# Gate and up products of a gated feed-forward by Strassen's seven products

**Profiler page.** How to read it: one execution, slowest core, us unless ns; L and a number is a source line. 1 busy time by engine, 2 the same in 40 slices (tenths; PEclk the granted TensorE clock), 3 DMA queues, 4 the chain that set the end, 5 groups by cost and what they waited for, 6 DMA issues and landing times.

```text
span 2602.3 us, 33115 instructions; the slowest of 8 cores (2562.6 to 2602.3 us)
## 1 busy us (share of the span) xinstructions
PE 2429.6 (93%) x10560; PEld 1113.3 (43%) x10560; DVE 1249.9 (48%) x1948; ACT 749.8 (29%) x1789; POOL 53.0 (2%) x31
## 2 busy tenths in 40 slices
PE   8999988878888887769999999999999999999998
PEld 3444433433444433334444444444444444444443
DVE  1132256756766775745334444444444444444424
ACT  0143255545555654421211111111111111111124
POOL 0000000000000001110000000000000000000002
PEclk9999999999999999979999999999999999999999
DMA  9655467778968779984653333444333344433323
GB/s 294 230 138 176 121 143 145 152 139 161 173 140 165 151 148 202 185 190 139 198 215 146 146 146 149 163 164 156 146 146 146 147 162 164 159 146 146 146 113 130
DMA packets 428168, 417.89 MB, mean 161 GB/s; under 512 B 364768, under 2 KB 365024, under 8 KB 396384
## 3 DMA queue, kind: packets, MB, share of 16 engines
q1 hardware_dynamic: 393728, 331.35, 43.7%
q10 hardware_dynamic: 34272, 84.43, 12.1%
HBM read 319.23 MB, written 8.39 MB: 126 GB/s over the span
## 4 chain that ended last, share of the span: by engine, by line
PE 77%; DMA 8%; DVE 6%; SPq 5%; issue 3%; ACT 1%; ACTq 0%; DVEq 0%
PE ps L858 34%; PE ps L836 17%; PE ps L393 8%; DMA pt<-pr 8%; SPq L684 4%; PE ps L467 4%; PE ps L383 4%; PE ps L702 4%; DVE nst L495 3%; PE ps L451 3%; PE ps L432 2%; DVE pr L538 1%; PE ps L431 1%; ACT pr L568 0%; DVE qh L262 0%
## 5 line engine op out<-in xcount | busy, mean ns | idle before, releaser
L858 PE MATMUL ps<-yT,w 128*128 128x512 f16 x4096 | 895.2, 379 | 2.1 <-DMA yT<-ybuf 2.1
L858 PEld LDWEIGHTS ps<-yT,w 128*128 128x128 f16 x4096 | 401.2, 98 | 486.8 <-issue 4.7
L495 DVE TENSOR_REDUCE nst<-ps 128x1 f32<-128x1024 f32 (+1 forms) x320 | 356.5, 1115 | 224.5 <-PE ps L432 223.1
L836 PE MATMUL ps<-wd,gated 128*128 128x512 f16 x2048 | 451.3, 379 | 1.1 <-DVE gated L927 1.1
L568 ACT ACTIVATE pr<-ps,nst 128x1024 f16<-128x1024 f32 (+1 forms) x320 | 329.3, 1029 | 375.4 <-DVE nst L495 373.1
L467 PE MATMUL ps<-wqh,xqr 128*128 128x512 f32 x768 | 399.7, 613 | 4.4 <-DMA xqr<-xqt 4.4
L927 DVE TENSOR_TENSOR gated<-gsil,ps 128x512 f16<-128x512 f16 x128 | 88.1, 688 | 651.7 <-PE ps L858 648.2
L882 ACT ACTIVATE gsil<-ps 128x512 f16<-128x512 f32 x128 | 76.3, 597 | 1072.3 <-PE ps L858 1072.3
L937 DVE SCALAR_TENSOR_TENSOR f<-ps,f 128x512 f32<-128x512 f32 x448 | 309.4, 692 | 77.6 <-DVE f L937 55.8
L836 PEld LDWEIGHTS ps<-wd,gated 128*128 128x128 f16 x2048 | 200.3, 98 | 243.0 <-issue 1.6
L451 PE MATMUL ps<-pt,kvt 128*128 128x256 f16 (+3 forms) x1152 | 154.9, 279 | 94.4 <-DMA pt<-pr 90.0
(11 more groups left out here) (69 smaller groups left out, 812.3 us busy)
## 6 DMA issues: line engine op xcount, KB each, us to landing
fst<-wg SPq DMA_DIRECT2D x64, 1024.0 KB, 7.1
fst<-wu SPq DMA_DIRECT2D x64, 1024.0 KB, 9.1
fst<-wd SPq DMA_DIRECT2D x64, 1024.0 KB, 4.9
xqr<-xqt ACTq DMA_DIRECT2D x96, 256.0 KB, 3.3
stg<-xT ACTq DMA_DIRECT2D x20, 1024.0 KB, 7.0
wost<-wo ACTq DMA_DIRECT2D x64, 256.0 KB, 4.4
stg<-xT SPq DMA_DIRECT2D x12, 1024.0 KB, 11.1
wqh<-wq ACTq DMA_DIRECT2D x48, 256.0 KB, 4.6
```

The costliest lines, as they stand in the source:

```text
L495: VE.tensor_reduce(n1, sm, axis=AX, op=OP.min).then_inc(mn, 1)
L836: i = TE.matmul(ps[:, 4 + do, :], gatedT[t % 8][:, 128 * tt:128 * (tt + 1)], wd16[t % 8][:, 512 * do:512 * (do + 1)], start=(j == 0), stop ...
L858: i = TE.matmul(ps[:, bank + n % 2, :], w16[(2 * t + k) % 4][:, c, :], yT[:, c, 512 * h:512 * (h + 1)], start=(c == 0), stop=(c == 15))
```

**Timings so far.**

| | before |
|---|---|
| median of 3 runs (lowest, highest) | 2599.08 us (2595.69, 2599.26) |
| profiled execution, its own time | 2603.46 us |
| its span in the trace, slowest core | 2602.3 us |
| spans of the 8 cores | 2562.6 to 2602.3 us |
| mean granted TensorE clock, slowest core | 0.982 |
| PE busy | 2429.6 us (93%) |
| VectorE busy | 1249.9 us (48%) |
| ScalarE busy | 749.8 us (29%) |
| GpSimd busy | 53.0 us (2%) |
| gate and up matmuls (line 858) | 4,096, 895.2 us busy |
| down matmuls (line 836) | 2,048, 451.3 us busy |

**Computes.**

```python
# x: [2, 4096, 2048]; 16 query heads, 4 key/value heads of 128; hidden 8192
x = layernorm(x + (attention(x) @ Wo + x))
gate = einsum('bsd,hd->bsh', x, w_gate)
up = einsum('bsd,hd->bsh', x, w_up)
ffn = einsum('bsh,dh->bsd', silu(gate) * up, w_down)
x = layernorm(x + ffn)
```

**Modification.** Two 128-row tiles of one weight matrix, the two halves of the 2,048 features and the two 128-row tiles of a pair of row tiles form a 2x2 by 2x2 block product. It is done with seven products instead of eight. The seven left factors (sums and differences of weight blocks, cast to float16) are made by ScalarE, VectorE and GpSimd; the seven right factors (sums and differences of normalized rows) are made once in the Wo stage and transposed by DMA. The results are combined in four PSUM banks with partial sums in `dif` and `zcp`. A unit `n` of the new loop is one pair of hidden tiles of gate (even) or up (odd), 64 units in all. Down groups have four matmuls throughout and stand between the products. Weight staging has four buffers instead of six. The host lays out the down weights differently and `jnk` moves.

```diff
+    yrow = [at(f"yrow{i}", [128, 1024], F16, (208 + 2 * i) * KB) for i in range(4)]
+    ylast = [at(f"ylast{i}", [128, 1024], F16, 2 * i * KB) for i in range(7)]
+    yT = [at(f"yT{i}", [128, 8, 512], F16, o * KB)
+          for i, o in enumerate((32, 40, 48, 56, 128, 136, 144))]
     f = at("f", [128, NT, D], F32, 152 * KB)
...
+    fst = [at(f"fst{i}", [128, 2048], F32, o * KB) for i, o in enumerate((96, 104, 64, 72))]
+    lw = [[at(f"lw{n}_{i}", [128, 8, 128], F16, (o + 2 * i) * KB) for i in range(7)]
+          for n, o in enumerate((80, 0))]
+    dif = at("dif", [128, 512], F32, 14 * KB)
+    zcp = at("zcp", [128, 512], F32, 94 * KB)
+    gsil = [at(f"gsil{i}", [128, 512], F16, (28 + i) * KB) for i in range(4)]
+    wd16 = [at(f"wd16_{i}", [128, 4, 512], F16, o * KB) for i, o in enumerate((16, 20, 24, 80, 84))]
...
+    def y_out(g, i):
+        o = 7 * (g // 2) + i
+        return yrow[o % 4] if g < 6 else ylast[i]
+    def y_ready(Q, g, i):
+        Q.wait_ge(y_f, 2 * g + 1 if i == 0 else 2 * g + 2)
+        o = 7 * (g // 2) + i
+        if g >= 6:
+            Q.wait_ge(woB_free, 1)
+        elif o >= 4:
+            Q.wait_ge(y_tr[o % 4], 16 * (o // 4))
...
+            y_ready(SE, g, 0 if g % 2 == 0 else 2)
+            if g % 2 == 0:
+                SE.copy(y_out(g, 0)[:], f[:, g, 0:1024]).then_inc(t_a, 1)
+            else:
+                SE.copy(y_out(g, 2)[:], f[:, g, 1024:2048]).then_inc(t_a, 1)
...
+            if g == 0:
+                VE.wait_ge(pv_mm, NQ)
+            if g % 2 == 0:
+                y_ready(VE, g, 1)
+                VE.tensor_tensor(y_out(g, 1)[:], f[:, g, 1024:2048], f[:, g, 0:1024],
+                                 op=OP.subtract).then_inc(t_v, 1)
+            else:
+                y_ready(VE, g, 3)
+                VE.tensor_tensor(y_out(g, 3)[:], f[:, g - 1, 0:1024], f[:, g, 1024:2048],
+                                 op=OP.add).then_inc(t_v, 1)
+                y_ready(VE, g, 4)
+                VE.tensor_tensor(y_out(g, 4)[:], f[:, g, 0:1024], f[:, g, 1024:2048],
+                                 op=OP.subtract).then_inc(t_v, 1)
+    def gpsimd_y(g):
+        y_ready(GP, g, 5)
+        GP.tensor_tensor(y_out(g, 5)[:], f[:, g - 1, 1024:2048], f[:, g, 1024:2048],
+                         op=OP.add).then_inc(t_g, 1)
+        y_ready(GP, g, 6)
+        GP.tensor_tensor(y_out(g, 6)[:], f[:, g - 1, 0:1024], f[:, g, 0:1024],
+                         op=OP.add).then_inc(t_g, 1)
+    def gpsimd_wo():
+        for g in (1, 3, 5):
+            gpsimd_y(g)
...
+    NMAT = 64
+    X, Y, Z, W = 0, 1, 2, 3
+    Y_OF = {2: 0, 4: 1, 5: 2, 1: 3, 3: 4, 7: 5, 6: 6}
+    def order(n):
+        return (4, 2, 5, 1, 3, 7, 6) if n == 0 else (4, 5, 2, 1, 3, 7, 6)
+    def done(n, i):
+        return 7 * n + order(n).index(i) + 1
+    def w_of(n, i):
+        return lw[n % 2][i - 1]
+    PIECE = [(n, k) for n in range(4) for k in range(2)]
+    for n in range(4, NMAT):
+        PIECE += [(-1, n - 4), (n, 0), (n, 1)]
+    PIECE += [(-1, w) for w in range(NMAT - 4, NMAT)]
+    number = {p: i for i, p in enumerate(PIECE)}
+    def landed(Q, p):
+        i = number[p]
+        Q.wait_ge(w_in[i % 4], 16 * (i // 4 + 1) + (48 if i % 4 >= 2 else 0))
+        return fst[i % 4]
+    def a_of(n):
+        a, b = fst[number[n, 0] % 4], fst[number[n, 1] % 4]
+        return a[:, 0:1024], a[:, 1024:2048], b[:, 0:1024], b[:, 1024:2048]
+    def place_free(Q, n):
+        if n == 0:
+            Q.wait_ge(wo_b, 32)
+        elif n == 1:
+            for i in range(7):
+                Q.wait_ge(yl_tr[i], 16)
         else:
...
+            Q.wait_ge(m_mm, 7 * (n - 1))
...
+        def free(i):
+            n, k = PIECE[i]
+            if n < 0:
+                SY.wait_ge(c_d, k + 1)
+            else:
+                SY.wait_ge(l_a, 2 * n + 2)
+                SY.wait_ge(l_v, count_v(n, 2))
+                SY.wait_ge(l_g, count_g(n, 6))
+        def transposes(a, sums):
+            for i in sums:
+                if i in (0, 2):
+                    SY.wait_ge(t_a, 2 * a + 1 + i // 2)
+                elif i in (1, 3, 4):
+                    SY.wait_ge(t_v, 3 * a + {1: 1, 3: 2, 4: 3}[i])
+                else:
+                    SY.wait_ge(t_g, 2 * a + i - 4)
+                o = 7 * a + i
+                SY.dma_start_transpose(yT[i][:, :, 128 * a:128 * (a + 1)], y_out(2 * a, i)[:]
+                                       ).then_inc(y_tr[o % 4] if a < 3 else yl_tr[i], 16)
         SY.wait_ge(wo_c, 16)
+        SY.wait_ge(pv_mm, NQ)
+        for a in range(3):
+            transposes(a, range(7))
+        for i in range(4):
+            SY.wait_ge(y_tr[i], 16 * (6 if i == 0 else 5))
+        SY.dma_start(f[:, 7, :], xq_d[ROW[7]]).then_inc(xf_in[7], 16)
+        SY.wait_ge(woB_free, 1)
         load(0)
         load(1)
...
+        transposes(3, (1, 0))
+        SY.wait_ge(wo_b, 32)
         load(2)
         load(3)
...
+        transposes(3, (2, 3, 4, 5, 6))
+        for i in range(4, len(PIECE)):
...
+    def down(n):
+        e = n // 32
+        tt, do = (n % 8, n % 32 // 8) if e < 15 else (n % 32 // 4, n % 4)
+        w = wd_slot(4 * e + do)
+        if n >= 4:
+            TE.wait_ge(f_add, n - 3)
+        for j in range(4):
+            c0 = 512 * (tt % 2) + 128 * (tt // 2)
+            i = TE.matmul(ps[:, 4 + n % 4, :], gatedT[4 * (e % 2) + j][:, c0:c0 + 128],
+                          w[:, j, :], start=(j == 0), stop=(j == 3))
+        i.then_inc(d_mm, 1)
+    def wd_slot(w):
+        return wd16[w % 3 if w < 60 else (0, 1, 3, 4)[w - 60]]
     def tensor_ffn():
...
+        TE.wait_ge(r_ev, 28)
+        for i in range(4):
+            TE.wait_ge(y_tr[i], 16 * (6 if i == 0 else 5))
+        for n in range(NMAT):
+            p, up = n // 2, n % 2
+            def read(q):
+                if n:
+                    TE.wait_ge((gated, silu)[up], 4 * ((n - 1) // 2) + q + 1)
+            for step, i in enumerate(order(n)):
+                if n == 0:
+                    TE.wait_ge(yl_tr[Y_OF[i]], 16)
+                bank, first = {1: (Z, True), 2: (Y, False), 3: (X, False), 4: (Y, True),
+                               5: (X, True), 6: (W, True), 7: (Z, False)}[i]
+                if i == 4:
+                    TE.wait_ge(l_a, 2 * n + 1)
+                    read(0)
+                    if n:
+                        TE.wait_ge(e_ok, n)
+                elif i == 5:
+                    TE.wait_ge(l_v, count_v(n, 5))
+                    read(1)
+                    if n:
+                        TE.wait_ge(g_ok, n)
+                elif i == 2:
+                    TE.wait_ge(m4_cp, n + 1)
+                    if n:
+                        TE.wait_ge(l_v, count_v(n, 2))
                     else:
...
+                        TE.wait_ge(l_g, count_g(0, 2))
+                elif i == 1:
+                    TE.wait_ge(l_g, count_g(n, 1))
+                    read(2)
+                elif i == 3:
+                    TE.wait_ge(d_ok, n + 1)
+                    TE.wait_ge(l_a, 2 * n + 2)
+                elif i == 7:
+                    TE.wait_ge(z_sv, n + 1)
+                    TE.wait_ge(l_g, count_g(n, 7))
+                else:
+                    TE.wait_ge(l_g, count_g(n, 6))
+                    read(3)
+                for c in range(8):
+                    mm = TE.matmul(ps[:, bank, :], w_of(n, i)[:, c, :], yT[Y_OF[i]][:, c, :],
+                                   start=(first and c == 0), stop=(c == 7),
+                                   skip_group_check=not first)
+                mm.then_inc(m_mm, 1)
+                if n >= 4:
+                    if step == 0:
+                        TE.wait_ge(c_d, n - 3)
+                        if n % 4 == 0:
+                            TE.wait_ge(gated, 2 * n)
+                            if n == 4:
+                                TE.wait_ge(r_ev, 32)
+                        down(8 * (n - 4))
+                    down(8 * (n - 4) + 1 + step)
         TE.wait_ge(c_d, 64)
         TE.wait_ge(gated, 128)
...
+        for n in range(480, 512):
+            down(n)
...
+        def weights(n, i):
+            landed(SE, (n, 1 if i == 4 else 0))
+            place_free(SE, n)
+            SE.copy(flat(w_of(n, i)), a_of(n)[3 if i == 4 else 0]).then_inc(l_a, 1)
+        def cast_down(w):
+            a = landed(SE, (-1, w))
+            if w >= 62:
+                SE.wait_ge(m_mm, 7 * 63)
+            if w >= 3:
+                SE.wait_ge(d_mm, 8 * (min(w, 61) - 2))
+            SE.copy(flat(wd_slot(w)), a[:]).then_inc(c_d, 1)
+        def act(n, q, bank, i):
+            SE.wait_ge(m_mm, done(n, i))
+            if n >= 2:
+                SE.wait_ge(gated, 4 * (n // 2 - 1) + q + 1)
+            SE.activation(gsil[q][:], ps[:, bank, :], ACT.Silu).then_inc(silu, 1)
+        weights(0, 4)
+        weights(0, 3)
         SE.preload_act_table_set(SILU_SET)
...
+        for n in range(NMAT):
+            SE.wait_ge(m_mm, done(n, 4))
```

(213 more changed lines are left out.)

1 line of the change is left out of this document (added).

**After the run.** Run time went down by 3.2%.

| | before | after |
|---|---|---|
| median (lowest, highest) | 2599.17 us (2595.69, 2698.3), 4 runs | 2518.84 us (2513.1, 2789.23), 4 runs |
| ratio, 95% interval | | 0.9677 (0.9617 to 0.9737) |
| profiled execution | 2603.46 us | 2523.63 us |
| its span, slowest core (core 5 in both) | 2602.3 us | 2522.6 us |
| spans of the 8 cores | 2562.6 to 2602.3 us | 2489.9 to 2522.6 us |

The ratio leaves out the two highest times, 2789.23 (an execution in which one die had a granted clock of 0.86 to 0.87 instead of 0.98) and 2698.3 (3.9% above the fastest of its kernel); without them the medians are 2599.08 and 2514.04 us.

The account below looks back on a forecast made before the run. The prediction took TensorE, never resting in the rewritten stretch, as the bound, so the matmul count is the time there. Its sum was 2599 - 110 + 3 + 18 + 10 = 2520 us; it said 2522 us, range 2503 to 2555.

Parts of the forecast that it names:

- The main cause: Feed-forward stretch where TensorE never rests: seven products of 8 matmuls replace 64 in 64 units, 512 fewer, -110.4 us.
- The added work: Per 19.0 us unit of 88 matmuls: VectorE some 14 us, GpSimd's weight sums 6, ScalarE about 8, mostly on engines with room.
- more groups: Matmul groups of the rewritten feed-forward stretch: more and shorter ones cost about +3 us in all.
- The bank sums: VectorE's bank sums in each unit start some microseconds ahead of the product waiting for them, since down groups lie between.
- The ramp: Feed-forward start: first product near 1272.6 after ScalarE's weight copy, product 3 until about 1285 behind late transposes; +16 us.
- The dip of the clock: Feed-forward start: a clock dip, sharing 2 us more with the four units without down groups.
- The tail: Last row tiles: 16 matmuls (3.45 us) each against a ScalarE and VectorE turn of about 4.7 us; eight times 1.2, +10 us.
- The way to slower: Copy-and-sum chain through four single banks holds TensorE 2 us in all 64 units: 128 us back, about 2648; slower 0.04.

**Why the prediction was right, and where its terms were not.**

The forecast was 2522 us (2503 to 2555); the kernel took 2518.84 us. The direction and the main term came from the mechanism that was forecast; that the total came within 4 us owes something to errors in the smaller terms that partly cancel.

- **The main cause: 512 fewer matmuls, forecast -110.4 us.** Held. In the steady stretch TensorE did not rest before (4,635 matmuls in 1,000 us) and did not rest after (4,635 again), so the count is the time. With one of the seven products repeated, which puts exactly 512 matmuls back and nothing else, the stretch from the last Wo matmul to the end grew by 111.1 us, and the kernel took 2624.72 us, 1.3% more than before the change.
- **The added work fits on the other engines; more groups cost +3 us.** The room was there, the +3 us were not: the steady stretch lost nothing. VectorE's load is 702 us per 1,000, or 13.3 us of the 19.0 of a unit, on average over units with and without gates; I had said 14 for one with gates, and my figures make between 12 and 13 on average. Two numbers behind it were too small. I took GpSimd's weight sums for about 2 us each from its cast; they took 2.99 on average, and VectorE's, guessed at 1.2, took 1.77, because the two run together (see below). It cost nothing in the steady units, where each has 19 us.
- **The bank sums come well ahead of the product that waits for them, since down groups lie between.** Right in its result; the reason is weaker than stated. With the eight down groups of each unit moved behind its seven products, and VectorE's sums of them to the end of its unit, a unit grew by only 0.2 us, 13 us in all.
- **The ramp, +16 us, and +2 for the four units without down groups and the clock.** This term was sized too small: the stretch ahead of the last 32 down groups lost 23.6 us more than before, not 18. The chain was named rightly: ScalarE's copy after the last layer norm, then product 3, which needs VectorE's bank difference, behind VectorE's weight sums. Its time was wrong. I let product 3 start about 23 us after Wo's last matmul (1285 against 1262.3), and it started 28.9 us after it: the last transpose landed only 23.5 us after Wo, and two weight sums and the difference took another 5.4 us to its start. (My own 23 us, less 6.9 for the four products ahead and the 2.1 waited before, make a ramp of about 14 us, not 16.)
- **The dip of the clock, a part of those +2.** TensorE ran at half rate after each of its two long pauses (granted clock 0.50 from 1277 to 1285 and from 1293.7 to 1299). The four products ahead of product 3 took 10.9 us instead of 6.9; that is the larger part of what the waits alone, 19.9 us against 2.1, leave out of the +23.6. But those 4 us are no separate cost, since product 3 waited for something else until after they were over. Behind it the 56 matmuls took 14.9 us, where the next 56 took 12.5: some 2.4 us, and the kernel before has a dip of its own worth 1.7. The short waits in the next units (0.8, 0.8 and 0.3 us) take up the 2 us by themselves.
- **What the ramp is worth mending.** With ScalarE's copy moved ahead of the norm, the first product came 5 to 9 us earlier after Wo and the end did not move (1257.9 against 1258.1 us from Wo's last matmul to the end); with VectorE's bank difference and first bank sum moved ahead of its weight sums in the first four units, the waits of 5, 0.8 and 0.8 us went and 3.3 us came back. The rest of the ramp was not taken apart.
- **The tail, +10 us.** Half of that: 13.4 us beyond its matmuls against 8.8, +4.7 us. I took the turn of ScalarE and VectorE for 4.7 us a row tile; the trace has 3.98 (variance written at 2492.18, then 2496.16). I had added up the four squares and their four read-outs to 3.2 us, but a read-out runs beside the next square: squares start 0.61 to 0.63 us apart, and from the first square (2492.97) to the end of the last read-out (2495.54) it is 2.57 us. The rest of the turn, 1.4 us, is near the 1.5 that I had. Eight times 3.98 - 3.45 is 4.2 us.
- **The way to slower, a wait of 2 us in every unit through the four banks.** Did not come: the three waits for the bank difference stand in the first three units, and none in the steady stretch; with nothing between the products it would have been 0.2 us a unit.

Added overheads forecast at 31 us came to 28.3; -5 on the tail, -3 in the steady part and +6 on the ramp partly cancel. That closeness is luck; the -110 us and the steady stretch without waits are not.

**What to carry to other kernels.**

Where TensorE issues without a gap and the other engines have room, as here, fewer matmuls are worth their full time, even if other engines must add hundreds of microseconds of sums for it; check the room per unit of work, and check that nothing waits in the window, not the whole-span shares. Then price the two ends apart from the middle: what the old order hid at the start (matmuls that needed only the first rows) and at the end (a long matmul tail over a short chain) comes back. The lower clock after a pause adds to it only where nothing later is waited for anyway: of the time lost to it here, 4 us were hidden in the wait of product 3. In adding up instructions of one engine, look in the trace whether they overlap: the read-outs of the tail did. And ahead of mending a late start, ask what is waited for last: VectorE's order of work held product 3, so bringing the first product forward by some 7 us was worth nothing.

**What the runs showed of the hardware.**

**VectorE and GpSimd stretch each other on sums of two SBUF operands.** Timeline of the kernel after, core 5:

```profile
1265.35 1.23 DVE L808 TENSOR_TENSOR ylast<-f 128x1024 f16<-128x1024 f32 x1 [0.17 <-DVE f L802]
...
1269.36 2.35 POOL L1218 TENSOR_TENSOR lw<-fst,fst 128x1024 f16<-128x1024 f32 x1
...
1274.68 1.23 DVE L812 TENSOR_TENSOR ylast<-f 128x1024 f16<-128x1024 f32 x1 [0.17 <-DVE f L802]
1274.71 3.40 POOL L820 TENSOR_TENSOR ylast<-f 128x1024 f16<-128x1024 f32 x1 [2.99 <-DVE f L802]
...
1275.82 3.37 DVE L815 TENSOR_TENSOR ylast<-f 128x1024 f16<-128x1024 f32 x1
...
1278.07 3.32 POOL L823 TENSOR_TENSOR ylast<-f 128x1024 f16<-128x1024 f32 x1
```

With no such sum on the other engine, one of 1,024 columns takes 1.23 us on VectorE and 2.35 on GpSimd (beside it ran only short VectorE instructions with at most one operand in SBUF). In the overlap it matters which came first. VectorE's sum at 1274.68 started 0.03 us ahead of GpSimd's and kept its 1.23 us; GpSimd's took 3.40, nearly the 3.6 of both one after the other. VectorE's next sum started while that one ran and took 3.37, and so on: the times fit two engines that take turns, a whole instruction each. Two rows of the whole feed-forward stage (busy, mean ns | idle before):

```profile
L1218 POOL TENSOR_TENSOR lw<-fst,fst 128x1024 f16<-128x1024 f32 x192 | 569.7, 2994 | 601.9 <-PE ps L1004 589.8 <-DMA fst<-wg 5.5 <-DMA fst<-wu 5.1
...
L1123 DVE SCALAR_TENSOR_TENSOR f<-ps,f 128x512 f32<-128x512 f32 x480 | 330.7, 689 | 165.6 <-PE ps L951 154.0 <-DVE f L1123 8.4 <-issue 0.4
```

VectorE's down sums, which read one operand from PSUM, stayed at 689 ns on average (692 before the change), though GpSimd worked beside many of them. The Trainium skill, page "Trainium Architecture — The Big Picture", section "What this means for kernel authors", says that the two engines share a port pair under an exclusive lock, not a split of bandwidth; the 1.23 and 3.4 us fit that, and the 689 ns show that it doesn't touch every VectorE operation. The Trainium skill, page "GPSIMD Engine Reference", section "Elementwise — side-by-side cycle accounting", gives 4497 ns for a `tensor_tensor` add of 2,048 float32 columns on GpSimd. Half of it, 2.25 us, is an estimate for 1,024 columns, and the 2.35 us here (with float16 written) are within 5% of it.

**Half rate after a pause.** The granted clock after the 12 us pause was at the lower of its two levels (1.2 of 2.4 GHz, 0.50 from 1277 to 1285): 8 matmuls took 3.57 us, where the steady stretch has 8 in 1.89. It was back at the upper level before the second pause and fell again over its 5.1 us (0.50 from 1293.7 to 1299). After the waits of 0.8 us it did not fall (1.00 from 1300 to 1400). Between these it varied: in the kernel before, cores that paused for 2.05, 2.10, 2.71 and 2.79 us lost 1.5 to 1.7 us to the lower clock behind the pause (256 matmuls in 56.9 and 57.1 us on three of them, against 55.4), one that paused for 2.60 us lost nothing (55.41), and those with 1.49 us and less lost nothing either.
